# Equivariant graph convolution: component-wise gathered vectors, one dense product with the radial weights, and one-hot rows made two steps back

### What does this kernel compute?

```python
R = jax.nn.relu(abs_distances[:, None] @ w1 + b1) @ w2 + b2      # (E, 320)
Y = spherical_harmonics(rel_vec)                                 # (E, 9)
Fj = features[src]                                               # (E, 32)
for i, (mo, lo) in enumerate(RS):                                # RS = [(8, 0), (8, 1)]
    acc = jnp.zeros((E, mo, 2 * lo + 1))
    for j, (mi, li) in enumerate(RS):
        n_lf = 2 * min(lo, li) + 1
        Rb = R[:, r_off:r_off + sz].reshape(E, mo, mi, n_lf)
        Fb = Fj[:, _F_OFFS[j]:_F_OFFS[j + 1]].reshape(E, mi, 2 * li + 1)
        for k, lf in enumerate(range(abs(lo - li), lo + li + 1)):
            C = _W3J[lo, lf, li]
            Yf = Y[:, lf * lf:(lf + 1) * (lf + 1)]
            acc = acc + _NORM[i] * jnp.einsum('euv,ef,evi,ofi->euo', Rb[..., k], Yf, Fb, C)
    msg_blocks.append(acc.reshape(E, -1))
out = jnp.zeros(...).at[dst].add(jnp.concatenate(msg_blocks, axis=-1))
...
x = _layernorm(x + _L0_gnn_ref(...)); x = _layernorm(x + _L1_gnn_ref(x, ...))
```

### Which lines change?

The table that is gathered from becomes 48 numbers wide: 8 scalars and the 8 vectors ordered by component, with components 0 and 1 repeated after component 2, so that a cross product is a difference of two shifted products. The unit vectors are stored with five components in the same way. The dot and cross products of three steps are formed by one `prepare` (five DVE operations), and `messages` ends three steps by two. In every step DVE forms one 512-wide product with the scalar-type weights and one 768-wide product (3 components, 8 outputs, 16 inputs) with the vector-type weights, straight from PSUM, and reduces both. POOL multiplies nothing any more, ACT no longer copies the weights out of PSUM, and copies the vectors once per three steps. ACT makes the one-hot matrix of step k at step k+2, and PE's sum of step k comes after the radial product of step k+4 where it came after that of step k+2. POOL's gathers start once the stage's set-up is done, and go six steps ahead as their slots come free, in groups of three steps. The message sums keep the component-wise order until the final residual.

```diff
+WIDE = 8 + 8 * 5
+        table1 = dram("table1", (P * BLOCKS, WIDE))
...
+        HELD = 96
+        feat = xg
-        unit = in_l1([NS, 2, 3])
+        unit = in_l1([NS, 2, 5])
-        wb = in_l1([S6, PAIR], parts=64)
-        rb = in_l1([2, 2, P])
-        gk = in_l1([2, 6, 3, 4])
-        ta = in_l1([2, 2, 16])
-        xo = in_l1([2, 2, 4, 16])
-        gp = in_l1([2, 2, 8, 12])
-        mg1 = in_l1([2, 2, 24])
-        msg = in_l1([2, 2, C])
+        wide = xs[:].rearrange("p a b c d -> p (a b c d)")[:, 2560:2560 + NB * WIDE].rearrange("p (b c) -> p b c", b=NB)
+        wb = at[0:64].rearrange("p a b c -> p (a b c)").rearrange("p (s e) -> p s e", s=S6)
+        mv = in_l1([2, 6, 24])
+        rp = in_l1([6, 24])
+        tq = in_l1([2, 6, 24])
+        gq = in_l1([2, 6, 3, 16])
+        msg = in_l1([2, 6, C + 8])
         stat = in_l1([4, NB])
-        sprod = xp[:, :, :, 0:24]
         pa = u[:]
         hid = xt
         w2e = sb("w2e", [65, 384])
-        pb = xs[:].rearrange("p a b c d -> p (a b c d)")[:, 0:4 * 384].rearrange("p (a b c) -> p a b c", a=2, b=2)
+        pb = xs[:].rearrange("p a b c d -> p (a b c d)")[:, 0:4 * 384].rearrange("p (a e i x) -> p a e i x", a=2, e=2, i=3)
...
-            sp.dma_start(table.rearrange("(p b) c -> p b c", p=P), xn[:, 0:BLOCKS, :]).then_inc(tab_new, 16)
+            sp.dma_start(table1.rearrange("(p b) c -> p b c", p=P), wide[:, 0:BLOCKS, :]).then_inc(tab_new, 16)
...
 
             def gather1(k, s):
 
-                pool.wait_ge(ta_done, AHEAD + k + 1 - S6)
-                pool.wait_ge(mix_done, START + (k - S6 + 1) * OPS)
-                pool.wait_ge(pb_done, AHEAD + k + 1 - S6)
+                pool.wait_ge(pa_done, HELD + k + 1 - S6)
+                pool.wait_ge(pb_done, HELD + k + 1 - S6)
                 then()
                 for e in range(2):
                     nc.gpsimd.indirect_dma_start(
-                        out=xg[:, s, e, 96:128], out_offset=None, in_=table,
+                        out=feat[:, s, e, 8:8 + WIDE], out_offset=None, in_=table1,
                         in_offset=bass.IndirectOffsetOnAxis(ap=idx[:, s, e:e + 1], axis=0)).then_inc(gat[s], 16)
 
...
-                pool.wait_ge(ta_done, AHEAD + k + 3 - S6)
+                pool.wait_ge(pa_done, HELD + k + 3 - S6)
...
-            def product(k, s):
-
-                r = s % 2
...
-                for e, n in ((0, 3), (1, 2)):
-                    last = nc.gpsimd.tensor_tensor(
...
-            pool.sem_inc(pb_done, AHEAD)
             pool.wait_ge(tab_new, 16 * (LAYERS + 1))
-            numbers1(0, 0)
-            for s in range(3):
-                gather1(s, s)
-            with pool.Fori(0, NS // S6 - 1) as i:
+            pool.wait_ge(l1_go, 1)
+            with pool.Fori(0, NS // S6) as i:
                 for s in range(S6):
-                    k = i * S6 + s
                     if s % 3 == 0:
-                        numbers1(k + 3, (s // 3 + 1) % 2)
-                    gather1(k + 3, (s + 3) % S6)
-                    product(k, s)
-            for s in range(S6):
-                k = NS - S6 + s
-                if s == 0:
-                    numbers1(k + 3, 1)
-                if s < 3:
-                    gather1(k + 3, s + 3)
-                product(k, s)
+                        numbers1(i * S6 + s, s // 3)
+                    gather1(i * S6 + s, s)
...
             def radial(k, r):
 
                 pe.wait_ge(hid_done, AHEAD + k + 1)
-                pe.wait_ge(rb_done, AHEAD + k - 1)
-                pe.wait_ge(mix_done, START + (k - 2) * OPS + 1)
+                pe.wait_ge(pa_done, HELD + k - 1)
+                pe.wait_ge(pb_done, HELD + k - 1)
                 for e in range(2):
                     rows = hid[0:65, r, e * P:(e + 1) * P]
                     pe.matmul(z_ps(r, 0, HC)[:, e, :], rows, w2e[:, 0:HC], start=True, stop=True)
                     last = pe.matmul(psum[:, 4 + r, e * P:(e + 1) * P], rows, w2e[:, HC:HC + P], start=True, stop=True)
                 last.then_inc(rr_done, 1)
 
-            def sum_messages(k, r):
+            def sum_messages(k, s, batch):
+
+                r = s % 2
                 pe.wait_ge(oh1_done, AHEAD + k + 1)
-                pe.wait_ge(mix_done, START + (k + 1) * OPS)
+                pe.wait_ge(msg_done, HELD + batch + 1)
+                pe.wait_ge(ad_done, HELD + k - 1)
                 for e in range(2):
-                    last = pe.matmul(psum[:, 6 + r, 0:C], oh[:, r, e, :], msg[:, r, e, :], start=(e == 0), stop=(e == 1))
+                    last = pe.matmul(psum[:, 6 + r, 0:C], oh[:, r, e, :], msg[:, s // 3, 2 * (s % 3) + e, 0:C], start=(e == 0), stop=(e == 1))
                 last.then_inc(ag1_done, 1)
 
-
             radial(0, 0)
-            for s in range(S6):
+            for s in range(3):
                 radial(s + 1, (s + 1) % 2)
-                if s > 0:
-                    sum_messages(s - 1, 1 - s % 2)
-            with pe.Fori(1, NS // S6 - 1) as i:
-                for s in range(S6):
-                    radial(i * S6 + s + 1, (s + 1) % 2)
-                    sum_messages(i * S6 + s - 1, 1 - s % 2)
-            for s in range(S6):
-                if s + 1 < S6:
-                    radial(NS - S6 + s + 1, (s + 1) % 2)
-                sum_messages(NS - S6 + s - 1, 1 - s % 2)
-            sum_messages(NS - 1, 1)
+            with pe.Fori(0, NS // S6 - 1) as i:
+                for s in range(3):
+                    radial(i * S6 + 3 + s + 1, s % 2)
+                    sum_messages(i * S6 + s, s, 2 * i)
+                for s in range(3):
...
-            def scalars(k, s, t):
-                act.wait_ge(gat[s], 32 * (LAYERS * GROUPS * BODIES) + 32 * t + 32)
-                act.wait_ge(mix_done, START + (k - 2) * OPS + 1)
-                op.copy(ta[:, s % 2, :, 0:8], xg[:, s, :, 96:104]).then_inc(ta_done, 1)
-
-            def matrices(k, half):
-
-                act.wait_ge(mix_done, START + (k - 3) * OPS)
-                r_ = unit[:, bass.ds(k, 3)].rearrange("p s e i -> p (s e) i")
-                g_ = gk[:, half]
-                op.copy(g_[:, :, :, 0], r_)
-                for o, i, c, sign in ((0, 1, 2, -1), (0, 2, 1, 1), (1, 0, 2, 1), (1, 2, 0, -1), (2, 0, 1, -1), (2, 1, 0, 1)):
-                    last = op.mul(g_[:, :, o, 1 + i], r_[:, :, c], float(sign))
-                last.then_inc(gk_done, 1)
...
-            def radial_out(k, r):
-                act.wait_ge(rr_done, AHEAD + k + 1)
-                act.wait_ge(pb_done, AHEAD + k - 1)
-                act.wait_ge(mix_done, START + (k - 2) * OPS + 5)
-                op.copy(rb[:, r].rearrange("p e c -> p (e c)"), psum[:, 4 + r, 0:2 * P]).then_inc(rb_done, 1)
+            def vectors(i, half, batch):
+
+                for s in range(3 * half, 3 * half + 3):
+                    act.wait_ge(gat[s], 32 * (LAYERS * GROUPS * BODIES) + 32 * i + 32)
+                act.wait_ge(pb_done, HELD + i * S6 + 3 * half - 3)
+                op.copy(gq[:, half, :, :, 0:8], feat[:, 3 * half:3 * half + 3, :, 16:40].rearrange("p s e (i v) -> p (s e) i v", i=3)).then_inc(fq_done, 1)
+
+            def act_step(i, s, batch, starts, ends):
+
+                k = i * S6 + s
+                if not ends or s + 2 < S6:
+                    hidden(k + 2, (s + 2) % S6, i + (s + 2) // S6)
+                if not starts or s >= 2:
+                    one_hot1(k - 2, s % 2)
+                if s % 3 == 1 and (not ends or s < 3):
+                    vectors(i + (s + 2) // S6, (s // 3 + 1) % 2, batch + 1)
...
             hidden(0, 0, 0)
             hidden(1, 1, 0)
-            scalars(0, 0, 0)
-            radial_out(0, 0)
...
+            five = wide[:, :, 8:WIDE].rearrange("p b (i v) -> p b i v", i=5)
+            three = xn[:, :, 8:C].rearrange("p b (v i) -> p b v i", i=3)
+            op.tensor_copy(wide[:, :, 0:8], xn[:, :, 0:8])
+            for i in range(5):
+                op.tensor_copy(five[:, :, i, :], three[:, :, :, i % 3])
+            seq(None)
+            v.sem_inc(x_new, 1)
...
-            for i, c in enumerate((1, 2, 0)):
+            for i, c in enumerate((1, 2, 0, 1, 2)):
                 op.tensor_tensor(unit[:, :, :, i], edges[:, :, :, c], norm[:, 1], ALU.mult)
             seq(None)
-            v.sem_inc(mix_done, START)
+            for counter in (pa_done, pr_done, pb_done, vr_done, dm_done, dt_done, t_done, q_done, rp_done, msg_done, ad_done):
+                v.sem_inc(counter, HELD)
             v.sem_inc(l1_go, 1)
 
...
-            def vectors(s):
-                return xg[:, s, :, 104:128].rearrange("p e (v i) -> p e v i", i=3)
-
-            def dot(k, s, t):
-
-                v.wait_ge(gat[s], 32 * (LAYERS * GROUPS * BODIES) + 32 * t + 32)
...
-            def dots(s):
-                return op.tensor_reduce(ta[:, s % 2, :, 8:16], sprod[:, s % 2].rearrange("p e (v i) -> p e v i", i=3), AX.X, ALU.add)
-
-            def add_messages(k, r):
```

(208 more changed lines are left out.)

50 lines of the change are left out of this document (6 added, 44 removed).

### What did one profiled run look like?

One profiled execution on the slowest core, in us unless ns is written; L12 is line 12 of the kernel. 1 busy time (PEld: TensorE's weight loads), 2 busy tenths in 40 slices (PEclk: granted clock), 3 DMA queues, 4 the chain that ended last, 5 costly groups with the idle time before them and its releaser, 6 DMA issues. The chain is left out here.

```text
span 9703.5 us, 180857 instructions
## 1 busy us (share of the span) xinstructions
PE 6644.2 (68%) x27124; PEld 4815.8 (50%) x27125; DVE 7465.0 (77%) x15346; ACT 3973.6 (41%) x14623; POOL 5056.5 (52%) x5548
## 2 busy tenths in 40 slices
PE   1777777775577777775577777776466666666666
PEld 0454555544355555544355545554455555555555
DVE  6677777774577777774577777775699999999999
ACT  0344544451255444452144444443144444444443
POOL 2555555521555555530455555540366666666666
PEclk7898999895799899996689989997555555555555
DMA  2111111110111111110111111110000000000001
GB/s 87 31 31 27 28 28 29 28 14 0 32 29 32 26 28 29 29 20 0 27 28 28 31 27 28 29 26 0 22 17 17 18 17 17 17 17 18 17 17 17
DMA packets 219588, 234.03 MB, mean 24 GB/s; under 512 B 74765, under 2 KB 200718, under 8 KB 219150
## 3 DMA queue, kind: packets, MB, share of 16 engines
q1 hardware_dynamic: 95630, 166.18, 5.9%
q0 software_dynamic: 123776, 66.31, 5.7%
HBM read 219.39 MB, written 12.80 MB: 24 GB/s over the span
## 5 line engine op out<-in xcount | busy, mean ns | idle before, releaser
L490 POOL DMA_INDIRECT xg<-table,idx x2880 | 2916.2, 1013 | 2437.5 <-issue 1341.1
L624 PE MATMUL psum<-px,oh 128*128 128x272 f32 x5760 | 1750.4, 428 | 835.3 <-issue 320.8
L609 PE MATMUL psum<-wz,xt 128*128 x6072 | 1972.4, 419 | 187.6 <-ACT lin L816 94.6
L624 PEld LDWEIGHTS psum<-px,oh 128*128 128x128 f32 x5760 | 1012.2, 196 | 1310.7 <-issue 1020.8
L609 PEld LDWEIGHTS psum<-wz,xt 128*128 128x128 f32 x6072 | 1015.1, 204 | 693.8 <-issue 298.8
L513 POOL DMA_INDIRECT xg<-table,idx x960 | 933.9, 973 | 583.4 <-issue 149.2
L796 ACT ACTIVATE dist<-iota_f,ndloc 128x128 f32<-128x128 f32 x2880 | 998.7, 394 | 464.2 <-PE psum L624 179.7
L1171 DVE TENSOR_TENSOR px<-xs,pg 128x528 f32 (+1 forms) x1440 | 1024.4, 712 | 207.7 <-issue 169.4
L1182 DVE TENSOR_TENSOR acc<-acc,psum 128x272 f32 x1440 | 630.6, 438 | 684.7 <-issue 562.2
L1152 DVE TENSOR_REDUCE lr<-u 128x16 f32<-128x512 f32 x1518 | 1037.6, 686 | 124.6 <-DVE u L1144 83.4
L759 PE MATMUL psum<-acc,oh 128*128 128x32 f32 x1920 | 509.8, 406 | 896.5 <-DVE acc L1508 894.8
(11 more groups left out here) (270 smaller groups left out, 9880.3 us busy)
## 6 DMA issues: line engine op xcount, KB each, us to landing
dr<-dlocs SPq DMA_DIRECT2D x480, 192.0 KB
xg<-table,idx POOLq DMA_INDIRECT x3840
acc<-w_rows SPq DMA_DIRECT2D x160, 192.0 KB
fl<-flags SPq DMA_DIRECT2D x30, 576.2 KB
flags<-fl SPq DMA_DIRECT2D x10, 576.2 KB, 3.2
table<-xn SPq DMA_DIRECT2D x4, 784.0 KB, 3.6
xp<-keys SPq DMA_DIRECT2D x5, 385.0 KB, 4.4
u<-keys SPq DMA_DIRECT2D x5, 385.0 KB, 4.4
```

What stands on the lines that cost most here:

```text
L490: nc.gpsimd.indirect_dma_start(out=xg[:, s % S6, t, 96:128], out_offset=None, in_=table, in_offset=bass.IndirectOffsetOnAxis(ap=idx[:, s, ...
L609: pe.matmul(out_z, xt[:, r, e * P:(e + 1) * P], wz[:, bass.ds(l, 1), :].rearrange("p o z -> p (o z)"), start=True, stop=False)
L624: last = pe.matmul(agg_ps(r), oh[:, r, e, :], px[:, r, e, :], start=(e == 0), stop=(e == 1))
```

### How long did it take before?

| what | value |
|---|---|
| time, median of 3 | 9670.92 us (9669.8 to 9671.51) |
| the profiled execution | 9705.39 us, its span 9703.5 us |
| DVE busy | 7465.0 us (77%) |
| PE busy | 6644.2 us (68%) |
| POOL busy | 5056.5 us (52%) |
| ACT busy | 3973.6 us (41%) |
| from 7400 to 9700 us, DVE busy | 2208.62 of 2300 us |
| from 7400 to 9700 us, PE / POOL / ACT busy | 1529.90 / 1565.07 / 935.06 us |
| granted TensorE clock, 7400 to 9700 us | 0.50 of full speed |

### Faster or slower?

The kernel now needs 7.8% less time.

The changed kernel takes 8921.75 us (median of 4, 8899.39 to 8925.62), where the kernel before takes 9671.22 us. The ratio is 0.922, with a 95% interval of 0.9204 to 0.9236, so it is faster by 749 us. The forecast was 8925 us.

The account below looks back on a forecast made before the run. VectorE was taken to bound the convolution, its step falling from 5.68 to 4.1 us with PE a near second limit: 9671 - 758 + 15 = 8928 us, predicted as 8925 us, range 8810 to 9090 us.

Parts of the forecast that it names:

- a step without overlap: Convolution step where no GpSimd multiply overlaps VectorE's: 4.14 us against 5.68 us, so GpSimd's multiplies cost about 1.5 us.
- the new step: VectorE in the changed convolution: two products, two reductions and an addition 3.48 us, with the small operations 4.18 us; taken as 4.1 us.
- the small ones: Seven VectorE operations of 144 elements for three steps, estimated at 0.30 us each, adding 0.70 us a step.
- 0.27 us for one 96-element multiply: VectorE duration in the kernel before, used to put the 32-element addition at 0.2 us.
- Neighbouring operations overlap: VectorE's adjacent operations overlap by about 0.1 us, and waits inside the preparation give some of this back.
- its sum of 4.18 us: VectorE's new convolution step before overlap and waits: 3.48 us plus 0.70 us; 4.1 us was then taken.
- 15 us for the set-up: Later first gathers, the wide table and the wider unit vectors give back about 15 us.
- the gathers would be in time: GpSimd needs about 8 us for six gathers of three steps, in 12.3 us, issued about four steps ahead.
- The way to a slower kernel: Gather bursts land late and each three-step batch waits; beyond 17.1 us a batch, near 9750 us; slower: 0.03.
- a near second limit: TensorE (PE) in the convolution: idles only 0.36 us of the 4.14 us clean step, at the 1.2 GHz level.
- 758 us off the convolution: Gain claimed for the convolution stage: 480 steps times (5.68 - 4.10) us.

### Why was the prediction right?

**The cause.** The main cause of the gain is that GpSimd multiplies nothing any more, together with an arrangement in which VectorE can take that work over cheaply. In the kernel before, VectorE's multiplies with both operands in SBUF stood still while GpSimd multiplied: the 48-element one took 1076 ns on average where it takes 199 ns undisturbed, the pair of 96 elements 1.08 us where it takes 0.53 us. With nothing but GpSimd's multiplies left out, the kernel before took 9020.8 us in place of 9709.0 us, 688 us less, and its step fell from 5.68 to 4.21 us. The whole change brought 749 us in the first measurement and 728 us in a second one. The Trainium skill, SBUF — State Buffer, section Who interferes with whom, says that a VectorE instruction with two SBUF inputs contends with a GpSimd instruction that reads SBUF, and one with at most one SBUF input does not, as long as it is outside the modes in which it uses both of its ports for one input. The traces agree: a 144-element multiply from SBUF went from 309 to 1383 ns when a GpSimd multiply that nobody waits for was added to the changed kernel, and the 768-element product from PSUM stayed at 948 ns.

**Where the work went.** The 640 products that GpSimd made in a step had to be made by VectorE. That alone would have undone most of the gain: with them on VectorE and all else as before, the kernel took 9486.8 us beside 9711.8 us, only 225 us less, because the step was 5.17 us. The changed kernel, measured beside it, took 8983.8 us: of its 728 us, 225 come without the new arrangement and the other 503 us only with it. The change pays for them by having fewer and wider operations: seven of 144 elements for three steps (0.31 us each, 0.72 us a step) where each step had nine small ones (the addition and the 128-element product among them), and one product of 768 elements straight from PSUM in 0.95 us where two multiplies of 384 from SBUF took 1.28 us. So the changed kernel forms all products and yet has a step of 4.03 us (4.11 us in the second profile), below the 4.21 us of the kernel that leaves 640 of them out.

**The steps of the prediction.** It held that VectorE set the pace at 5.68 us a step, and that a step without overlap, 4.14 us in the trace, shows what GpSimd's multiplies cost, about 1.5 us. Measured: 1.47 us. It summed the new step from durations of the kernel before: two operations of 512 elements and two of 768 at 0.69 and 0.95 us, an addition of 0.2 us, and 0.70 us for the small ones. Measured: 3.26, 0.18 and 0.72 us, 4.16 us beside the 4.18 us forecast. (Its 0.27 us for one 96-element multiply is half of a pair that overlaps; one alone takes 0.31 us, as one of 144 elements does, so its 0.30 us for these was close without a good reason.) Neighbouring operations overlap by a little under 0.1 us, as it said, and over a step that is more than it allowed for: the durations add up to 4.16 us and VectorE is busy for 3.69 us, so 0.47 us overlap, and 0.33 us of waits give most of it back. The two came to 0.13 us where the prediction, which took 4.1 us for its sum of 4.18 us, reckoned with 0.08 us; it had worked out neither. It set aside 15 us for the set-up, and that grew by 13.6 us. It judged that the gathers would be in time: from 7600 to 8800 us no wait of VectorE for a gather is recorded. ScalarE's copy of the vectors waits for gathers up to 7.0 us at a time and 380 us in all, yet VectorE waits for that copy 0.6 us in 1200 (13.0 us in the second profile of the same kernel). The way to a slower kernel, late bursts of gathers, did not come about.

**What it left thin.** It called TensorE a near second limit. TensorE is busy for 87% of the new step, but with a third of its radial product left out the kernel became only 30 us faster, no more than two measurements of the unaltered changed kernel differ by. The larger waits of VectorE, some 60 us in 1200 before two of its operations, have for the most part no engine as their cause in the profile and remained when TensorE was relieved. Nearly half of them come once for each pass of VectorE's loop, 0.51 us before the first operation of every second batch; what the rest are stays open. And it did not name the part of the change on which the gain depends. The one-hot matrix made two steps back looks like a detail. With it made in its own step, the changed kernel took 9744.8 us beside 9709.0 us: ScalarE waits for TensorE's sum, and only then makes the next hidden layer, without which TensorE has nothing to multiply, so each step goes once around the two of them in 5.74 us. The prediction took a step without that round for granted, and would have been some 800 us off had the change left this out.

**What the profile did not settle.** The profiles of the two kernels differ by 806 us, the medians by 749 us. 26 us of the 57 lie in layers that the change does not touch. The changed kernel's own step differed between two profiled executions, 4.03 and 4.11 us, with equal durations of its operations; VectorE's waits were 25 us longer in 1200 us in the second. That the forecast of 8925 us came within 4 us of the measured 8922 us is therefore in part luck: it took 758 us off the convolution where the two profiles differ by 793 us, and the second measurement, brought to the first one's scale by its ratio of 0.9251, would be 8947 us.

### What carries over to other kernels?

Before work is handed to GpSimd to relieve VectorE, look at what VectorE does meanwhile: where the mean duration of a small multiply with both operands in SBUF is far above its shortest (here 1076 against 199 ns), the help may cost more than it gives (here VectorE forming all products itself, all else as before, was 225 us faster). A stretched duration counts as busy time, so VectorE's 96% hid it. Price a rearrangement by a step of the trace in which the disturbance happens to be absent, and then add up the new operations. When an in-order engine feeds two consumers, as ScalarE does here, check for a wait that closes a loop between engines; one such wait ate some 760 us here.

### What was not expected of the hardware?

VectorE's operation can be recorded as starting ahead of the GpSimd multiply that holds it. In the run with the added multiply, a 144-element multiply started at 8207.68 us, and GpSimd's at 8208.14 us, 0.46 us later, when the former would have been done after 0.31 us; it ended at 8209.31 us, 0.17 us after GpSimd's. In the kernel before, the stretched pair started 0.29 us ahead of GpSimd's. The same memory section of the Trainium skill (SBUF — State Buffer, SBUF: two separate sides) says that whichever of the two starts first gets the ports for the whole instruction; by the starts as recorded here, that is not what happened, though recorded spans of GpSimd are rough.

Gathers did not stretch the multiplies: of 184 pairs of 96 elements beside a gather and no multiply, none was long, although each gather keeps GpSimd busy for about 1 us. But the 16-element copy of the kernel before, which has one input, took over 0.3 us in 56 of 352 steps (7600 to 9600 us) where it nearly always takes 0.16 or 0.17 us otherwise, and each time a gather ended within 0.05 us of its end:

```profile
7617.41 1.01 POOL L513 DMA_INDIRECT xg<-table,idx  x1 [0.91 <-POOL idx L520]
...
7618.07 0.31 DVE L1504 COPY acc<-acc 128x16 f32<-128x16 f32 x1
```

No run tests whether the gather is the reason.

A VectorE multiply of 384 elements with both operands in SBUF, the vectors read with a stride of three elements, took 682 ns, so 768 products cost 1.28 us, where 768 products with one operand in PSUM and the vectors stored by component took 0.95 us. They differ in a third way too, two operations instead of one. Which of the differences does it was not tried.
